# Five buffers for y, a scaling on VectorE and a variance on GpSimd in a fused attention and convolution kernel

**Profile.** The page is one execution under the profiler, slowest core; times in us unless marked ns, Lnnn a source line. Parts: engine busy times, 40 slices in busy tenths (PEclk is TensorE's granted clock), DMA queues, the critical chain, the costliest instruction groups (busy, mean ns, idle before and its releaser), DMA issues.

```text
span 8068.6 us, 176057 instructions
## 1 busy us (share of the span) xinstructions
PE 6902.7 (86%) x61474; PEld 3746.0 (46%) x61474; DVE 6782.0 (84%) x6028; ACT 5220.2 (65%) x8705; POOL 4998.9 (62%) x1787
## 2 busy tenths in 40 slices
PE   4999897979988979798888989989979788887877
PEld 2555454435544544455554444545544344444444
DVE  5999997979999979799999788999978656665555
ACT  2777775447777744577777336777764366666666
POOL 3888882048888800688887008888850166666666
PEclk7999998989999989899999989999989889888988
DMA  5111104921111069111110880111117667776665
GB/s 198 39 48 44 45 37 139 311 95 48 45 45 40 38 198 300 53 45 42 45 44 32 260 256 34 47 45 47 45 55 226 171 163 167 171 170 159 155 159 136
DMA packets 673639, 887.03 MB, mean 110 GB/s; under 512 B 51185, under 2 KB 458737, under 8 KB 655857
## 3 DMA queue, kind: packets, MB, share of 16 engines
q1 hardware_dynamic: 672880, 877.51, 36.3%
HBM read 569.03 MB, written 308.28 MB: 109 GB/s over the span
## 4 chain that ended last, share of the span: by engine, by line
issue 48%; DVE 22%; PE 21%; ACT 4%; POOL 3%; DVEq 1%; ACTq 1%; DMA 0%; POOLq 0%; SPq 0%
DVE ps L1357 13%; PE ps L1238 11%; PE ps L1033 4%; PE ps L1159 3%; DVE arena L1357 2%; DVE arena L1568 2%; ACT arena L952 1%; POOL arena L694 1%; PE ps L1046 1%; POOL arena L697 1%; PE ps L1053 1%; DVE var L1333 1%; DVE arena L1476 1%; DVE arena L1565 1%; DVE arena L1482 1%
## 5 line engine op out<-in xcount | busy, mean ns | idle before, releaser
L1357 DVE SCALAR_TENSOR_TENSOR ps<-arena,dw,ps 128x1024 f32<-128x1024 f32 (+1 forms) x3136 | 3802.6, 1275 | 207.5 <-ACT ps L772 190.8
L1033 PE MATMUL ps<-arena 128*128 128x512 f32 x6912 | 3179.8, 601 | 68.6 <-ACT arena L761 54.6
L664 POOL TENSOR_TENSOR arena<-arena 128x1024 f32<-128x1024 f32 (+1 forms) x1024 | 2405.2, 2349 | 634.0 <-ACT arena L783 577.3
L1033 PEld LDWEIGHTS ps<-arena 128*128 128x128 f32 x6912 | 1260.5, 193 | 1334.1 <-issue 1225.1
L1238 PE MATMUL ps<-arena 32*26 32x512 f32 x34560 | 1336.7, 653 | 312.9 <-issue 210.8
L635 POOL TENSOR_TENSOR arena<-arena 128x1536 f32<-128x1536 f32 x128 | 440.4, 3442 | 1388.1 <-ACT arena L742 1388.1
L1238 PEld LDWEIGHTS ps<-arena 32*26 32x26 f32 x34560 | 705.0, 102 | 944.0 <-issue 739.1
L1159 PE MATMUL ps<-arena 128*128 128x512 f32 x2304 | 1053.4, 603 | 5.5 <-ACT arena L894 5.5
L761 ACT ACTIVATE arena<-ps,bias_u 128x512 f32<-128x512 f32 x1152 | 780.5, 678 | 356.3 <-PE ps L1033 355.9
L783 ACT ACTIVATE arena<-arena,dw 128x1024 f32<-128x1024 f32 (+1 forms) x768 | 872.3, 1136 | 157.4 <-POOL arena L664 157.2
L694 POOL TENSOR_TENSOR arena<-arena 128x2143 f32<-128x2143 f32 x120 | 553.5, 4613 | 582.3 <-ACT arena L952 582.3
(11 more groups left out here) (142 smaller groups left out, 7101.4 us busy)
## 6 DMA issues: line engine op xcount, KB each, us to landing
arena<-in_x SPq DMA_DIRECT2D x224, 768.0 KB, 5.7
arena<-x_scratch SPq DMA_DIRECT2D x480, 256.0 KB, 4.7
arena<-in_x SPq DMA_DIRECT2D x64, 1536.0 KB, 6.3
arena<-v_scratch SPq DMA_DIRECT2D x128, 768.0 KB, 6.5
x_scratch<-arena SPq DMA_DIRECT2D x384, 256.0 KB, 3.2
v_scratch<-arena SPq DMA_DIRECT2D x180, 512.0 KB, 2.6
out<-arena SPq DMA_DIRECT2D x1536, 52.0 KB
arena<-in_toep SPq DMA_DIRECT2D x96, 364.0 KB, 6.3
```

Source lines behind the costliest of these rows:

```text
L664: nc.gpsimd.tensor_tensor(acc, acc, part, ALU.add).then_inc(pool_step, 1)
L1033: ins = mm(ps[:, 4 + t % 2, :], wc[:, k, P * m:P * (m + 1)], xin[:, odd, k, TILE * j:TILE * (j + 1)], start=(k == 0), stop=(k == G - 1))
L1357: V.scalar_tensor_tensor(out=dst if last else acc, in0=ubuf[:, m, r0 + dy:r1 + dy, dx:dx + W], scalar=dw[:, m, 3 * dy + dx:3 * dy + dx + 1 ...
```

**Old kernel.**

| what | value |
|---|---|
| median of 3 runs | 8051.25 us (8040.48 to 8081.99) |
| the profiled execution: its own time, its span | 8070.44 us, 8068.6 us |
| busy over the span: PE, DVE, ACT, POOL | 86%, 84%, 65%, 62% |
| window 132 to 1070 us (blocks of the first image): busy PE, DVE, ACT, POOL | 847.83, 885.84, 710.88, 800.33 us of 938 |
| window 6425 to 8060 us (last stage): busy PE, DVE, ACT, POOL | 1332.55, 974.19, 1067.08, 1063.79 us of 1635 |
| granted TensorE clock, the same two windows | 0.98, 0.89 |
| DMA share, the same two windows | 0.12, 0.67 |

**Reference program.**

```python
x = x + L0(gn(x))   # channel layer norm, 1x1 convolutions to q, k, v, depthwise 3x3 on each,
                    # attention over channels in 8 heads, channel layer norm
x = x + L1(gn(x))

def _L1_conv_ref(x, w_avg, b_avg, w_max, b_max, w_mix, gamma, beta):
    x_avg = x.mean(axis=(2, 3))
    x_max = x.max(axis=(2, 3))
    x_w = gelu(x_avg @ w_avg.T + b_avg + x_max @ w_max.T + b_max)
    xr = (x_w[:, :, None] * w_mix[None, :, :]).reshape(b, c, 7, 7)
    Gx = jnp.sqrt(jnp.sum(xr * xr, axis=(2, 3), keepdims=True))
    Nx = Gx / (Gx.mean(axis=1, keepdims=True) + EPS)
    kern = gamma[None] * (xr * Nx) + beta[None]
    return depthwise_7x7(x, kern)          # one kernel for each image and channel
```

**Patch.** In the last stage y gets five buffers in place of two, and og two in place of five. ScalarE's y waits for the unit three before instead of two before; GpSimd's pair sum now waits itself for `rest_done` of unit u - 2, since its buffers s2 and s4 stay double. The scaling of the convolution moves from ScalarE (four operations a unit, or sixteen in every fifth unit) to one VectorE operation ahead of the add. ScalarE issues four of a unit's 16 stores, SyncE twelve. In the block stage the subtraction that gives the variance moves from VectorE to GpSimd, between two steps of its first chunk; epsilon is now added by ScalarE in its copy.

```diff
--- before.py
+++ after.py
@@ -20,6 +20,7 @@
 HEAD = C // HEADS
 EPS_GN = 1e-5
 EPS_LN = 1e-5
+assert EPS_LN == EPS_GN
 EPS_NORM = 1e-12
 EPS_NX = 1e-6
 
@@ -225,14 +226,14 @@
         toep, o = carve(o, 2, NY, CG, K7, OUT_Y)
         boxw, o = carve(o, 2, SG, OUT_Y)
         xw, o = carve(o, UNITS, CG * B, W)
-        y, o = carve(o, 2, CG * B, XP)
+        y, o = carve(o, UNITS, CG * B, XP)
         s2, o = carve(o, 2, CG * B, XP)
         s4, o = carve(o, 2, CG * B, XP)
         wT, spare = carve(o, 2, G, C)
         d4, spare = carve(spare, 2, P, B)
         wmx, spare = carve(spare, G, K7 * K7)
         wsq, spare = carve(spare, G, K7 * K7)
-        og, o = carve(o, UNITS, NY, B, W)
+        og, o = carve(o, 2, NY, B, W)
         assert spare <= o
         l1v, o = carve(o, 16, G, B)
         l1s, o = carve(o, 10, G)
@@ -346,7 +347,7 @@
         rest_done = sem("rest_done")
         scaled = sem("scaled")
         summed = sem("summed")
-        og_stored = [sem(f"og_stored{i}") for i in range(UNITS)]
+        og_stored = [sem(f"og_stored{i}") for i in range(2)]
 
         wqk = wc.rearrange("p k (m c) -> p k m c", c=P)
         xr = x.rearrange("b (g p) h w -> b p g (h w)", p=P)
@@ -387,14 +388,14 @@
         def rows_turned_by(i, k):
             return [r for r in range(rows_of(i)[0], RB) if (6 * r + 5) // 4 == k]
 
-        def result_rows(m, k, c, b):
+        def result_rows(m, k, s, c, b):
             if k < NY:
                 n = OUT_Y
                 dst = out[b, bass.ds(m * SG + (CG * k + c), 1), 0:LAST_Y].rearrange("a (r j) w -> (a j) r w", r=NY)
             else:
                 n = H - LAST_Y
                 dst = out[b, bass.ds(m * SG, SG), LAST_Y:H].rearrange("(r c) j w -> c j r w", c=CG)[c]
-            return dst, og[WIN_Y * c:WIN_Y * c + n, k, :, b, :]
+            return dst, og[WIN_Y * c:WIN_Y * c + n, s, :, b, :]
 
         def supergroups(eng, body, ahead=False):
             with eng.Fori(0, NSG // 2 - ahead) as k:
@@ -607,14 +608,14 @@
                         load_window(m + 1, k)
                     sp.wait_ge(summed, m * UNITS + (k + 2))
                     sp.sem_inc(passed, 1)
-                    for c in range(CG):
+                    for c in range(CG - 1):
                         for b in range(B):
-                            dst, src = result_rows(m, k, c, b)
-                            sp.dma_start(dst, src).then_inc(og_stored[k], 16)
+                            dst, src = result_rows(m, k, (par * UNITS + k) % 2, c, b)
+                            sp.dma_start(dst, src).then_inc(og_stored[(par * UNITS + k) % 2], 16)
 
             supergroups(sp, units, True)
-            for k in range(UNITS):
-                sp.wait_ge(og_stored[k], 16 * SG * (NSG + 1))
+            for s in range(2):
+                sp.wait_ge(og_stored[s], 16 * SG * (NSG * UNITS // 2 + 1))
 
 
         @block.gpsimd
@@ -634,6 +635,12 @@
                 px = xin[:, odd, :, TILE * j:TILE * (j + 1)]
                 nc.gpsimd.tensor_tensor(px, px, rs[:, TILE * j:TILE * (j + 1)].unsqueeze(1).broadcast_to([P, G, TILE]),
                                         ALU.mult).then_inc(xn_ready, 1)
+
+            def variance(n):
+
+                pool.wait_ge(stats_copied, n + 1)
+                pool.sem_inc(passed, 1)
+                nc.gpsimd.tensor_tensor(var[:], sqm[:], mu2[:], ALU.subtract).then_inc(var_ready, 1)
 
             def chunk(n, i, c, between={}):
 
@@ -668,11 +675,12 @@
                 assert step == POOL_OPS
 
             def image(b, last_image):
+                variance(b * NB)
                 for j in range(HALVES):
                     normalise(b * NB, 0, j)
 
                 def first(n, i, odd, half, idx):
-                    chunk(n, i, 0)
+                    chunk(n, i, 0, {} if i == NB - 1 else {5: lambda: variance(n + 1)})
                     chunk(n, i, 1, {} if i == NB - 1 else {0: lambda: normalise(n + 1, 1 - odd, 0),
                                                             1: lambda: normalise(n + 1, 1 - odd, 1)})
 
@@ -687,9 +695,10 @@
                 for k in range(UNITS):
                     s = (par * UNITS + k) % 2
                     n = CG * B * XP
-                    flat = [t[:, s].rearrange("p a x -> p (a x)") for t in (y, s2, s4)]
+                    flat = [t.rearrange("p a x -> p (a x)") for t in (y[:, k], s2[:, s], s4[:, s])]
 
                     pool.wait_ge(yw_ready, m * UNITS + (k + 1))
+                    pool.wait_ge(rest_done, m * UNITS + (k + 1))
                     pool.sem_inc(passed, 1)
                     nc.gpsimd.tensor_tensor(flat[1][:, 0:n - 1], flat[0][:, 0:n - 1], flat[0][:, 1:n], ALU.add).then_inc(pair_ready, 1)
                     pool.wait_ge(pair_ready, m * UNITS + (k + 1))
@@ -729,7 +738,7 @@
 
             def copy_stats(n):
                 act.wait_ge(stat_ready, n + 1)
-                A(sqm[:], ps[:, 6, W:2 * W], ACT.Copy)
+                A(sqm[:], ps[:, 6, W:2 * W], ACT.Identity, bias=eps_gn[:, 0:1])
                 A(mu2[:], ps[:, 6, 0:W], ACT.Square, bias=zero1[:, 0:1]).then_inc(stats_copied, 1)
 
             def root(n):
@@ -941,7 +950,10 @@
                     s = (par * UNITS + k) % 2
 
                     act.wait_ge(xw_in[k], m * (16 * NY) + 16 * NY)
-                    act.wait_ge(rest_done, m * UNITS + (k + 1))
+                    if half is not None:
+                        act.wait_ge(rest_done, m * UNITS + (k + 3) - UNITS)
+                    elif par > 0:
+                        act.wait_ge(rest_done, k + 3)
                     act.sem_inc(passed, 1)
                     for c in range(CG):
                         for b in range(B):
@@ -949,32 +961,31 @@
                                 scale, bias = (chb[:, v, bass.ds(m * SG + (CG * k + c), 1), b] for v in range(2))
                             else:
                                 scale, bias = (chl[:, v, bass.ds(m, 1), c, b] for v in range(2))
-                            ins = A(y[:, s, B * c + b, PAD:PAD + W], xw[:, k, B * c + b, :], ACT.Identity, bias=bias, scale=scale)
+                            ins = A(y[:, k, B * c + b, PAD:PAD + W], xw[:, k, B * c + b, :], ACT.Identity, bias=bias, scale=scale)
                     ins.then_inc(yw_ready, 1)
-                    if k > 0:
-                        scale_sums(m, k - 1)
-                    elif half is not None or par > 0:
-                        scale_sums(m - 1, UNITS - 1)
-
-            def scale_sums(m, k):
-
-                act.wait_ge(conv_done, m * UNITS + (k + 1))
-                act.wait_ge(og_stored[k], m * (16 * SG) + 16 * SG)
-                act.sem_inc(passed, 1)
+                    if half is None and par == 0 and k < 2:
+                        continue
+
+                    act.wait_ge(summed, m * UNITS + k)
+                    act.sem_inc(passed, 1)
+                    if k >= 2:
+                        store(m, k - 2, s)
+                    else:
+                        store(m - 1, UNITS + k - 2, s)
+
+            def store(m, k, s):
                 for b in range(B):
-                    if k < NY:
-                        ins = A(og[:, k, :, b, :], ps[:, 0:NY, W * b:W * (b + 1)], ACT.Copy, scale=so[:, bass.ds(m * NY + k, 1), b])
-                        continue
-                    for r in range(NY):
-                        ins = A(og[:, k, r, b, :], ps[:, r, W * b:W * (b + 1)], ACT.Copy, scale=so[:, bass.ds(m * NY + r, 1), b])
-                ins.then_inc(scaled, 1)
+                    dst, src = result_rows(m, k, s, CG - 1, b)
+                    act.dma_start(dst, src).then_inc(og_stored[s], 16)
 
             for odd in range(2):
                 units(odd, odd, None, False)
             with act.Fori(0, NSG // 2 - 1) as j:
                 for odd in range(2):
                     units(j * 2 + (2 + odd), odd, j, False)
-            scale_sums(NSG - 1, UNITS - 1)
+            for k in range(UNITS - 2, UNITS):
+                act.wait_ge(summed, NSG * UNITS - UNITS + (k + 2))
+                store(NSG - 1, k, (UNITS + k) % 2)
 
 
         @block.tensor
@@ -1250,7 +1261,7 @@
                     pe.sem_inc(passed, 1)
                     for kx in range(K7):
                         ins = accumulate(0, lambda r, c: toep[WIN_Y * r:WIN_Y * (r + 1), par, k if k < NY else r, c, kx],
-                                         windows(y[:, s], kx), kx == 0, kx == K7 - 1)
+                                         windows(y[:, k], kx), kx == 0, kx == K7 - 1)
                     ins.then_inc(conv_done, 1)
 
                     def boxes(r, c):
@@ -1329,10 +1340,8 @@
             group_norm(1, gn_r[:], gn_nb[:], then)
 
             def invert(n):
-                dve.wait_ge(stats_copied, n + 1)
-                V.scalar_tensor_tensor(out=var[:], in0=sqm[:], scalar=EPS_LN, in1=mu2[:], op0=ALU.add, op1=ALU.subtract
-                                       ).then_inc(var_ready, 1)
                 dve.wait_ge(var_ready, n + 1)
```

(29 more changed lines are left out.)

**Outcome.** Slower: a run takes 0.87% more time than it did.

The changed kernel takes 8148.41 us (median of 4 runs, 8142.41 to 8150.69). The kernel before, with one run more beside it, takes 8066.62 us. The ratio is 1.0087, 95% interval 1.0063 to 1.011: slower, by about 0.9%. The quotient of these two medians is 1.0101, inside the interval.

What follows compares the result with a forecast made beforehand. VectorE was taken to pace the block stage, and the four sums of VectorE and GpSimd, standing in line, the last stage. 8051 - 50 + 72 gave 8073 us, range 7930 to 8140.

Steps and rivals of the forecast that it cites:

- Both signs: Block stage predicted faster, by 50 us; last stage predicted slower, by 72 us.
- The last stage's term: Last stage: GpSimd's and VectorE's four sums stand in line, 0.6 us more for each of 120 units, 72 us lost.
- a regular unit of the new cycle: Last stage: four sums in line from one rest_done to the next, 14.1 us, or 14.2 with every fifth unit's box weights.
- The block stage's term: Block stage: VectorE sheds the 1.15 us variance in about 60 blocks, 69 us at most, counted as 50 us saved.
- the cut: Block stage: gain lowered from 69 us at most to 50 us because VectorE also waits a little for ScalarE.
- VectorE's scaling is nearly free: Last stage: VectorE's new scaling, some 2.3 us, lies beside its wait for the next rest_done.
- GpSimd had room for the variance: Block stage: GpSimd has waits of its own, so it can take the subtraction that costs VectorE 1.15 us.
- ScalarE's relief: Last stage: ScalarE loses work but is off the path; no gain was counted for it.

**Why the prediction was right in its mechanism and off in its sizes.**

The prediction was 8073 us, no real change, as the sum of a gain of 50 us in the block stage and a loss of 72 us in the last stage. Measured was a loss of about 0.9% (ratio 1.0087, 1.0063 to 1.011; 8148 against 8067 us). Both signs were right and both terms too small: the block stage gained 85 us and the last stage lost 164. The first error took back 35 us of the second's 92, so the total came out closer than its terms, by luck. As a time, 8148 us lies 8 us above the range of 7930 to 8140; as a ratio to the 8051 us that the forecast started from, the range was 0.985 to 1.011, and the measured ratio lies inside it.

**The main cause.** The kernel is slower because GpSimd's sums start too early in the last stage. With five buffers y is ready ahead of time, so what releases GpSimd's pair sum is `rest_done`, the end of a unit's box products (the last matrix products of the unit, which need the sum of seven neighbours that the four sums form). From then on GpSimd's two sums and VectorE's two hold each other up in turn: pair sum, VectorE's first, quad sum, VectorE's second, and only then the box products whose end releases the next pair sum. VectorE's two sums grew from 2.41 and 3.31 us to 4.06 and 5.04 us, and the stage from 1636 to 1800 us. With one wait more in the changed kernel, which holds GpSimd back until VectorE has ended its last sum, all of it came back: 7979 us in total, a stage of 1635 us, and sums of 2.38, 2.39, 3.76 and 3.76 us. With only ScalarE's y put back behind `rest_done`, so that GpSimd is late again, the kernel took 7996 us. Both runs keep VectorE's scaling, the two og buffers and the stores on two engines, so none of these costs the 164 us. Nor does TensorE's granted clock account for it, which fell from 0.89 to 0.87 of full speed on average over this stage: the kernel before with only the variance moved had 0.91 there, and its last stage, the same code, took no less (1648 us against 1636).

**How the hold-up is read.** In the kernel before, VectorE's second sum (line 1568) began 0.38 us after GpSimd's pair sum, took 5.71 us in place of 2.39, and ended 2.24 us after that sum did. In this stage VectorE is held where both inputs lie in the arena, the kernel's large SBUF buffer; its scaling and its add, which read PSUM, take 2.28 to 2.29 us with GpSimd at work beside them. The Trainium skill has the rule ("SBUF — State Buffer", summary of rules for kernel authors): if VectorE has two SBUF inputs while GpSimd's operation reads SBUF, the one that issues second waits for the other to end. The trace agrees, with the 5.71 us above. In the changed kernel the two take turns: GpSimd's waiting sum goes first after VectorE's, although VectorE's next begins 0.14 us later (0.25 us in a unit of the kernel before, with the same outcome). That is why VectorE's two sums, back to back in its program, each wait for one of GpSimd's.

**The last stage's term was sized from the wrong pair of numbers.** I set a regular unit of the new cycle, 14.1 us (14.2 with the box weights), against the old mean of 13.6 us and took the difference for all units. The undisturbed cycle, pair sum to pair sum, was even shorter, 13.46 us, since the box products and the release after them took about 1.6 us and not 2.2. But the old mean of 13.57 us, from one add to the next, was made of unequal units: 54 of 119 took under 12.5 us, down to 10.06, and 25 took over 16; the median was 12.95. In the changed kernel only one took under 12.5 us, and 27 over 16; the median was 14.02. A cycle of 13.46 us has almost no units that catch up, so what a long unit loses stays lost, and the mean became 14.95 us. With GpSimd held back, 46 units were under 12.5 us again, with 26 over 16. The step that failed is the comparison of a lower bound with a mean. On 119 units the 1.38 us between the means make the 164 us.

**The block stage's term was too small.** I took 69 us, 1.15 for each of 60 blocks, as the most, and cut it to 50 because VectorE has some waits for ScalarE there. The stage became 85 us shorter, and with the variance moved alone the kernel took 7983 us against 8074. From 132 us to the start of the last stage VectorE's busy time fell from 5739 to 5669 us: the 69 us were a good size for the work. The rest, 15 us, is idle time, and the cut was the step that failed: the waits did not take back any of the gain but fell too, as the idle time before the taps shows, first of the kernel before and then of the changed one:

```profile
L1357 DVE SCALAR_TENSOR_TENSOR ps<-arena,dw,ps 128x1024 f32<-128x1024 f32 (+1 forms) x3136 | 3802.6, 1275 | 207.5 <-ACT ps L772 190.8
L1366 DVE SCALAR_TENSOR_TENSOR ps<-arena,dw,ps 128x1024 f32<-128x1024 f32 (+1 forms) x3136 | 3801.2, 1275 | 191.7 <-ACT ps L781 175.0
```

Why they fell was not isolated.

**The variance was held in the same way.** Neither the prediction nor my reading of the rows saw that most of the 1.15 us was no work. In the kernel before, the first variance of an image meets an idle GpSimd; a later one begins beside GpSimd's product sum (line 664):

```profile
132.23 0.29 DVE L1333 SCALAR_TENSOR_TENSOR var<-sqm,mu 128x128 f32<-128x128 f32 x1 [12.42 <-ACT mu L733]
...
741.48 2.37 POOL L664 TENSOR_TENSOR arena<-arena 128x1024 f32<-128x1024 f32 x1 [0.67 <-ACT arena L783]
...
742.84 1.15 DVE L1333 SCALAR_TENSOR_TENSOR var<-sqm,mu 128x128 f32<-128x128 f32 x1
```

Alone it took 0.29 us, in all four images. In the other 60 blocks it ended 0.15 us after the GpSimd operation beside which it had begun, and took 1.13 us at the median. At these lengths about 50 of the 85 us (60 times 0.84, an estimate) were hold. So the block stage gained mostly because a hold went away, and the last stage lost because holds were added.

**What the prediction had right beside this.** VectorE's scaling is nearly free: with it moved back to ScalarE the kernel took 8133 us, 15 us less than with it, although VectorE lost 255 us of work; the intervals of the two ratios overlap. GpSimd had room for the variance. ScalarE's relief bought nothing by itself: its busy time in the last stage fell from 1067 to 742 us, and with the scaling back on it (1061 us) the kernel was no slower.

**What the description of the change had wrong.** It says that ScalarE's y waits for the unit three before. By the code, y of unit u waits for `rest_done` of unit u - 5, as five buffers allow; what keeps ScalarE from running further ahead is the store of unit u - 2, which stands between y of unit u and the next. The reasoning on GpSimd's release does not hang on it.

**What stays open.** Every tenth unit, where the loop over pairs of supergroups starts again, is the longest on average: 17.0 us before, 20.6 in the changed kernel (11 units, 39 of the 164 us), and still 19.6 with GpSimd held back, where shorter units made up for it. TensorE shows idle time without a releaser there (3.67, 2.73 and 2.58 us in the longest one of the changed kernel, 23.2 us). Why it grew was not tried.

**What to carry to other kernels.**

More buffers for an early step also move the release of the steps behind it: ask which engine then starts sooner, and what it will run beside. Where two engines hold each other up on the same memory, the order in which they start can cost or save as much as a piece of work does, and one more wait can make a kernel faster (here by 169 us). A short operation beside a long one of the other engine may be mostly hold: look for an execution of it where that engine is idle before pricing it. A new cycle's length is a floor for nearly every unit; set it against the short units of the kernel before too, not against their mean alone, since those are what made up for the long ones.

**What the runs showed of the hardware that was not expected.**

VectorE at 1649 us busy of 1800 was not the bound: the busy share counts holding like work. With GpSimd held back by one wait, the same instructions of VectorE (503 in either window over the last stage) were busy for 1162 us of 1630. On GpSimd the subtraction of 128x128 elements took 0.46 us, VectorE's combined operation on the same tiles (it adds epsilon too) 0.29 us with GpSimd idle and 1.13 us at the median beside GpSimd's work, so moving it to the slower engine paid because of the hold, not because the operation is cheaper there.
